# The order of the two gates in each gate unit, in a recurrent layer on 8 cores

**Trace summary.** How to read it: one execution, slowest core, us unless ns; L and a number is a source line. 1 busy time by engine, 2 the same in 40 slices (tenths; PEclk the granted TensorE clock), 3 DMA queues, 4 the chain that set the end, 5 groups by cost and what they waited for, 6 DMA issues and landing times.

```text
span 623.7 us, 7236 instructions; the slowest of 8 cores (612.7 to 623.7 us)
## 1 busy us (share of the span) xinstructions
PE 566.2 (91%) x2560; PEld 251.8 (40%) x2560; DVE 358.1 (57%) x415; ACT 302.5 (48%) x317; POOL 49.2 (8%) x96
## 2 busy tenths in 40 slices
PE   2999999999999999999999998495999999999940
PEld 0334444444444444444444443141444444444410
DVE  0154444413777776777777662554578547646773
ACT  2153000016677777776767731231348445635556
POOL 2004000001111111111110030011001000100000
PEclk9999999999999999999999998698899999999985
DMA  8899800003334433433340299297117812930513
GB/s 166 150 298 162 137 0 1 1 9 60 51 50 61 76 51 51 64 55 50 52 68 17 45 223 283 103 215 244 35 34 154 252 40 59 281 95 17 118 69 135
DMA packets 38387, 62.90 MB, mean 101 GB/s; under 512 B 19408, under 2 KB 19408, under 8 KB 38352
## 3 DMA queue, kind: packets, MB, share of 16 engines
q0 software_dynamic: 13248, 29.37, 25.2%
q1 hardware_dynamic: 24960, 33.04, 20.2%
q10 hardware_dynamic: 144, 0.04, 0.0%
HBM read 68.72 MB, written 8.39 MB: 124 GB/s over the span
## 4 chain that ended last, share of the span: by engine, by line
PE 76%; DMA 13%; DVE 4%; issue 3%; ACT 2%; POOL 1%; DVEq 0%; SPq 0%; ACTq 0%; POOLq 0%
PE ps L357 35%; PE ps L390 15%; PE ps L342 9%; PE ps L299 6%; PE ps L399 6%; PE ps L401 5%; DMA A<-rows 5%; DMA SL<-Wffn 4%; DMA A<-Wxf 3%; DMA A<-x 1%; DVE A L622 1%; DVE A L627 1%; DVE A L572 1%; POOL A L262 0%; DVE A L585 0%
## 5 line engine op out<-in xcount | busy, mean ns | idle before, releaser
L357 PE MATMUL ps<-A,SL 128*128 128x512 bf16 x1024 | 221.2, 379 | 0.0
L357 PEld LDWEIGHTS ps<-A,SL 128*128 128x128 bf16 x1024 | 100.2, 98 | 120.8
L390 PE MATMUL ps<-A 128*128 128x512 bf16 x512 | 118.6, 390 | 21.7 <-DVE A L595 7.8
L550 DVE TENSOR_SCALAR A<-ps,vecs_sb 128x512 bf16<-128x512 f32 x64 | 47.1, 750 | 78.5 <-PE ps L299 47.3
L390 PEld LDWEIGHTS ps<-A 128*128 128x128 bf16 x512 | 50.3, 100 | 87.7 <-issue 32.0
L299 PE MATMUL ps<-A 128*128 128x512 bf16 x256 | 60.8, 400 | 14.4 <-DMA A<-Wxf 13.0
L448 ACT ACTIVATE A<-ps,vecs_sb 128x2048 f32<-128x2048 f32 x16 | 31.5, 1969 | 84.6 <-PE ps L357 84.4
L566 DVE TENSOR_TENSOR A<-A 128x2048 f32<-128x2048 f32 x16 | 36.7, 2292 | 51.3 <-ACT A L456 51.3
L342 PE MATMUL ps<-A 128*128 128x512 bf16 x256 | 55.4, 379 | 0.0
L399 PE MATMUL ps<-A,WO 128*128 128x512 bf16 x192 | 47.1, 390 | 0.0
L451 ACT ACTIVATE A<-ps,vecs_sb 128x2048 f32<-128x2048 f32 x16 | 31.5, 1969 | 32.0 <-PE ps L357 32.0
(11 more groups left out here) (78 smaller groups left out, 430.6 us busy)
## 6 DMA issues: line engine op xcount, KB each, us to landing
A<-x SPq DMA_DIRECT2D x31, 512.0 KB, 10.6
A<-xt SPq DMA_DIRECT2D x16, 512.0 KB, 7.6
SL<-Wffn POOLq DMA_DIRECT2D x8, 512.0 KB, 7.5
out<-SL POOLq DMA_DIRECT2D x6, 512.0 KB, 6.1
out<-A SPq DMA_DIRECT2D x6, 512.0 KB, 2.7
A<-Wxf POOLq DMA_DIRECT2D x8, 256.0 KB, 20.1
A<-Wxb POOLq DMA_DIRECT2D x8, 256.0 KB, 11.3
SL<-Wgxf POOLq DMA_DIRECT2D x8, 256.0 KB, 3.8
```

What stands on the lines that cost most here:

```text
L357: mm = e.matmul(bank(4 * g + t), slab_ap[2 * g + n % 2][:, k * 128:(k + 1) * 128], xb.ap()[:, k * 2048 + t * 512: k * 2048 + (t + 1) * 512 ...
L390: mm = e.matmul(tile_pair(it)[:, h * 512:(h + 1) * 512], lhs, rhs[:, h * 512:(h + 1) * 512], start=k == 0, stop=k == CH - 1)
L550: e.tensor_scalar_add(xb.ap()[:, o * 2048 + q * 512: o * 2048 + (q + 1) * 512], bank(u % 8), vcol(bias, o)).then_inc(s_xb, 1)
```

**Old kernel.**

| | us | share of the span |
|---|---|---|
| TensorE matmuls, busy | 566.2 | 91% |
| VectorE, busy | 358.1 | 57% |
| ScalarE, busy | 302.5 | 48% |
| gate matmuls (L357), busy; idle before them | 221.2; 0.0 | 35% |
| sigmoids (L448, L451), busy | 31.5 each | 5% each |

**Computes.**

```python
def _rglru(x, a_logit, Wx, bx, Wgx, bgx, Wga, bga, Wo, bo, reverse):
    a_expit = sigmoid(a_logit)
    x = x @ Wx + bx
    gate_x = sigmoid(x @ Wgx + bgx)
    gate_a = sigmoid(x @ Wga + bga)
    a = gate_a * a_expit
    xin = sqrt(1.0 - a * a) * (gate_x * x)
    h = linear_scan(a, xin, reverse)      # h[t] = a[t] * h[t-1] + xin[t]
    return h @ Wo + bo
...
xg = gelu(x)
x_fwd = _rglru(xg, ..., reverse=False)
x_bwd = _rglru(xg, ..., reverse=True)
y = (x_fwd + x_bwd) / 2 + x
y = gelu(y) @ ld_W + ld_b + x
x = layernorm(x + y)
w = (weights >= 0.0) * 2.0 - 1.0
f = clip((x @ w.T) * scale + bias, -100, 100)
out = layernorm(x + f)                    # x: (8, 2048, 1024), all widths 1024
```

**Patch.** In each unit the gate of a now comes first on TensorE and on ScalarE. On ScalarE the sigmoid of the x gate comes after the square root. VectorE waits for one sigmoid before a and for the other before the product with x. The output projection begins with the banks of the a gate.

```diff
@@ tensor_program
         for n in range(16):
             xb = A2 if n < CH else A3
-            for g in range(2):
+            for g in (1, 0):
                 if n == 0:
-                    e.wait_ge(s_xb, 60 + 4 * g)
+                    e.wait_ge(s_xb, 64)
                 else:
-                    e.wait_ge(s_sig, 2 * (n - 1) + g + 1)
+                    e.wait_ge(s_sig, 2 * n - g)
...
         e.wait_ge(s_scan, 8)
-        for o in range(CH):
-            e.wait_ge(s_sig, 31 + o // 4)
+        for o in (4, 5, 6, 7, 0, 1, 2, 3):
+            e.wait_ge(s_sig, 31 if o >= 4 else 32)
@@ scalar_program
         for n in range(16):
             o, p = n % CH, n % 2
-            e.wait_ge(s_gx, n + 1)
+            e.wait_ge(s_ga, n + 1)
             if n >= 2:
                 e.wait_ge(s_scan, n - 1)
-            e.activation(gx_ap[p], bank(0, 4), AF.Sigmoid, bias=vcol("bgxf" if n < CH else "bgxb", o)
-                         ).then_inc(s_sig, 1)
-            e.wait_ge(s_ga, n + 1)
             e.activation(ga_ap[p], bank(4, 4), AF.Sigmoid, bias=vcol("bgaf" if n < CH else "bgab", o)
                          ).then_inc(s_sig, 1)
             e.wait_ge(s_a, n + 1)
             e.activation(tb_ap[p], ab_ap[p], AF.Square).then_inc(s_asq, 1)
             e.wait_ge(s_asq, n + 1)
             e.activation(tb_ap[p], tb_ap[p], AF.Sqrt, bias=1.0, scale=-1.0).then_inc(s_t, 1)
+            e.wait_ge(s_gx, n + 1)
+            e.activation(gx_ap[p], bank(0, 4), AF.Sigmoid, bias=vcol("bgxf" if n < CH else "bgxb", o)
+                         ).then_inc(s_sig, 1)
@@ vector_program
         for n in range(16):
             d, o, p = n // CH, n % CH, n % 2
-            e.wait_ge(s_sig, 2 * n + 2)
+            e.wait_ge(s_sig, 2 * n + 1)
             if n >= 2:
                 e.wait_ge(s_scan, n - 1)
             e.tensor_single_scalar(ab_ap[p], ga_ap[p], dvec_sb[:, 8 * d + o: 8 * d + o + 1], ALU.mult
                                    ).then_inc(s_a, 1)
+            e.wait_ge(s_sig, 2 * n + 2)
             e.tensor_mul(gx_ap[p], gx_ap[p], (A2 if d == 0 else A3).ap()[:, o * 2048:(o + 1) * 2048]
                          ).then_inc(s_gxx, 1)
```

**Forecast.** The prediction took the ScalarE-VectorE gate loop, 19.2 us a round against TensorE's 13.8, to bound the kernel: 624.5 + 81 (15 rounds of 5.4) − 4 (row loads further ahead) = 701 us, range 692 to 711.

**Outcome.** Slower: a run takes 12.5% more time than it did.

The changed kernel takes 702.67 us (median of 4 runs, 701.52 to 756.06; the highest is a disturbed execution and not in the ratio) against 624.15 us for the kernel before. The ratio is 1.1254, with a 95% interval from 1.1219 to 1.1289: 12.5% slower. The profiled execution took 701.52 us, with a span of 700.0 us on the slowest core, 76.3 us more than before.

A forecast was written before the change was run, and what follows sets the result against it.

The forecast's parts named there:

- one round would take 19.2 us: Gate stage, ScalarE-VectorE loop: with x sigmoid and x product inside, a round grows from 13.5 to 19.2 us.
- the prediction's way to 623 us: Gate stage: x sigmoid runs ahead of the root, loop stays 13.5 us; chances: faster 0.01, within 2% 0.03.
- The terms of the round: Gate loop: 13.5 us plus table load 1.28, sigmoid 1.97, x product 2.28 and some 0.15 handing over.
- a slowed unit some 16 us: TensorE, gate stage: matmuls slowed after idle need some 16 us a unit, under 19.2, so the clock shouldn't bind.
- foreseen at about 5 us: TensorE, gate stage: it waits some 5 us a unit for the x banks, whatever it does first.
- one term was too large: Behind the gate stage: other loads further ahead, so 4 us come off; TensorE had idled 7.83 us for row loads.
- at about the old moment: Gate stage start: the first scan ends about when it did, a's earlier start paying for the longer round.
- instead of 5.4: Gate stage: each of the 15 rounds after the first adds 5.4 us, 81 us in all.

**Why the prediction was right.**

**The main cause: the change lengthened a loop of ScalarE and VectorE from below TensorE's pace to far above it.** The prediction said that the x sigmoid, placed behind the square root, would join the loop that runs from making a through the square, the root and the scan to the next a. It said one round would take 19.2 us where TensorE had set 13.8 us. The trace of the changed kernel shows a round of 19.13 us, 18.62 of them work, and 15 rounds of 5.31 us more make 79.7 us, against a loss of 78.5. The x sigmoid did run behind the root, its table load 0.02 us after the root's end, and not ahead of it, which was the prediction's way to 623 us. With the x sigmoid alone moved back ahead of the square, and the new order kept on TensorE and VectorE, the kernel took 621.99 us instead of 702.67.

**The terms of the round.** The forecast added a table load, a sigmoid and a product with x, 5.53 us, to a loop of 13.5 us. The cost of table loads was tested alone: with the root replaced by a square, which needs no other table (the result is then another), the round fell by 2.70 us for two loads and the kernel to 660.07 us. The sigmoid and the product were not tested one by one; their lengths, 1.97 and 2.29 us, are read from the trace. The Trainium skill (ScalarE: Activation LUTs, What ACT_TABLE_LOAD costs) puts a switch at about 2.66 us, the load and a drain of about 1.38 us. The trace agrees on the load, 1.28 us, but not on the drain: a switch taken out of the loop shortened it by 1.35 us on average.

**The loop is closed by program order on VectorE.** In one round of the changed kernel the sigmoid that the next a needs ended at 321.39 + 1.96 = 323.35 us, but a began at 330.79 us, behind two products and a scan. The semaphores did not hold it there: of the scans they ask only for the one a unit earlier. With the next a moved ahead of the scan in VectorE's program, and the x sigmoid left behind the root, the kernel took 625.86 us. The Trainium skill (PSUM — Partial Sum Buffer, Engine vs sequencer instructions) calls the queues of ScalarE and VectorE "strict FIFO"; both runs agree with it.

**TensorE's clock does not bind.** The prediction gave a slowed unit some 16 us; it took 15.66 us of the 19.13, at a mean granted clock of 0.91: 0.58 in the first 4.06 us of matmuls behind the wait, near the lower of the two levels (1.2 GHz), and 1.00, the upper (2.4 GHz), in the 11.50 us from there on. With half of the gate matmuls left out, the clock in a round was 0.77 and the round still 19.13 us. TensorE's idle time in the unit was foreseen at about 5 us and is 3.5 to 3.9 us, because the slower matmuls fill 1.8 us of it; by the prediction's own 16 us it should have said some 3.

**Behind the stage, one term was too large.** Behind the gate stage TensorE waits for row loads, and the prediction took 4 us off there, since a slower gate stage would leave the other loads further ahead. The stretch from the last scan to the matmuls that wait for the row loads became 2.0 us shorter, not 4, and only 0.3 of it is TensorE's idle time right before them, 7.54 us (7.83 before); the second row load was used 27.4 us behind the last scan instead of 29.4. No run shows why the loads came sooner. The first scan was to end "at about the old moment" and ended 1.2 us sooner. Fifteen rounds added 5.31 us each instead of 5.4, which took away another 1.3 us. That these small errors nearly cancel is luck: the span grew by 76.3 us where 77 were forecast, and the time came to 702.67 us against 701.

**What to carry to other kernels.**

Before an instruction is moved, find the loops that run from one unit to the next through the engines' program orders, and add up each of them; the unit takes as long as the longest, however idle each engine looks. Here ScalarE was busy 48% and VectorE 57% of the span, yet a loop of 13.5 us lay just under TensorE's 13.8 us, and three instructions that had run beside it cost their full length once they joined it. Such a loop is opened at either end: with the sigmoid ahead of the square, or with the next a ahead of the scan.

**What the runs showed of the hardware.**

What a table switch cost this loop differed with the two activations around it. With the root replaced by a square that needs no other table, the x sigmoid, which does not read the square's result, began at 324.71 us, before the square ahead of it ended at 322.89 + 1.91 = 324.80 us: without a table load between them the two overlap by 0.09 us. The second square reads the first one's result and began 0.09 us behind its end. So the load before the root cost the loop 1.28 us (3.28 us from the start of the square to that of the root, 2.00 without the load), as long as the load itself, and the load before the sigmoid 1.40 us (3.22 against 1.82). The sigmoid was also 0.02 us shorter, and together that is the 2.70 us. That reading the other's result makes the difference is argued from these pairs; no run was made for it.
